# Row maxima of an attention layer: pairs of plain key chunks by a difference and a Relu on ScalarE; two small steps moved

### Which function is being tuned?

```python
B, S, D = 2, 2048, 256; H, DK = 16, 64
q, k, v = shape(x @ wq), shape(x @ wk), shape(x @ wv)          # heads of 64
scores = einsum('bhqd,bhkd->bhqk', q, k) + position_bias
attn = softmax(scores, axis=-1)
out = einsum('bhqk,bhkd->bhqd', attn, v) @ wo
```

### What was edited?

For queries of one tile, two plain chunks of keys that lie side by side and have the same far bias become a pair. The first piece of a pair multiplies by the difference of their keys, and ScalarE writes its positive part to `twin`; the second piece multiplies by the even chunk, and VectorE takes the maximum of its sum with `twin`, as max(a, b) = a + relu(b - a). Pairs come right after the first piece of a group, so that their first pieces fall on a period's first step; 14 pairs stand among the 64 pieces of a batch and pair of heads. VectorE writes the key differences `kd` when it makes the low parts of the keys. `far_rows` goes from VectorE to ScalarE, and `low_output` from the rest of step 10 to the head of that step's period on VectorE.

```diff
-def piece_of(u):
-    return u // KC, u % KC
+def piece_plan(c):
+    pairs, rest = [], []
+    for t in range(QT):
+        i = QT * c + t
+        rest += [(t, kc, "near") for kc in range(KC) if mixed(i, kc)]
+        for far in (False, True):
+            plain = [kc for kc in range(KC) if not mixed(i, kc) and (4 * kc - i >= 2) == far]
+            for even in (0, 2):
+                if even in plain and even + 1 in plain:
+                    pairs += [(t, even, "less"), (t, even, "pair")]
+                    plain = [kc for kc in plain if kc not in (even, even + 1)]
+            rest += [(t, kc, "single") for kc in plain]
+    return rest[:1] + pairs + rest[1:]
...
+        twin = ew16[:, 0, 0, :].bitcast(f32).rearrange("p (h n) -> p h n", h=2)
+        kd = ew16[:, 0, 1, :].rearrange("p (b n k) -> p b n k", b=B, n=2)
...
             def piece(G, g, u):
-                t, kc = piece_of(u)
+                t, kc, way = piece_of(c, u)
+                keys = kd[:, b, kc // 2, :] if way == "less" else kh[b][:, 512 * kc:512 * kc + 512]
...
+            def far_rows(pair, buf):          # on ScalarE
+                for h in range(2):
+                    nc.scalar.activation(eq[64 * h:64 * h + 32, buf, :].rearrange("p (t q) -> p t q", q=128),
+                                         rowc[64 * h:64 * h + 32, 0:QT].unsqueeze(2).broadcast_to((32, QT, 128)), ACT.Copy,
+                                         scale=farv[64 * h:64 * h + 32, 0, bass.ds(2 * pair + h, 1)]).then_inc(far_set, 1)
+            def rise_of_piece(G, g, u):
+                if piece_of(g % CHUNKS, u)[2] == "less":
+                    act.wait_ge(pre_ready, G * PIECES + u + 1)
+                    nc.scalar.activation(twin[:, :, :], pre[:, :, :], ACT.Relu).then_inc(pre_used, 2)
...
                 for n in range(0, STEPS, 2):  # ScalarE
+                    g, s, _ = step_of(n)
+                    ahead, u = piece_at(s)
+                    rise_of_piece(i * SLOTS + g + ahead, (g + ahead) % SLOTS, u)
                     for m in (n + 2, n + 3):
                         bands = probs(i, m, bands)
...
+                if f in (5, 7):               # VectorE, in low()
+                    even = kh[b][:, QC * (t - 1):QC * t]
+                    nc.vector.scalar_tensor_tensor(kd[:, b, t // 2, :], bank, 1.0 / W_UNIT, even, ALU.mult, ALU.subtract).then_inc(kd_v, 1)
...
+                if way == "less":             # VectorE, in piece_max()
+                    return
                 dve.wait_ge(pre_ready, G * PIECES + u + 1)
-                if near:
+                if way == "pair":
+                    nc.vector.memset(tick[0:1, u:u + 1], 0.0)
+                    for h in range(2):
+                        nc.vector.tensor_tensor_reduce(pre[:, h, :], pre[:, h, :], twin[:, h, :], 1.0, NEG, ALU.add, ALU.max,
+                                                       mpart[:, c, h, t, kc:kc + 1, 0]).then_inc(pre_used, 1)
+                elif way == "near":
...
-                    if s == 4 and g == 0:     # VectorE; now the same on ScalarE
-                        dve.wait_ge(st_ready, i * STEPS + 2)
-                        far_rows(i, 1)
-                    if s == 4 and g == SLOTS - 1:
-                        dve.wait_ge(st_ready, i * STEPS + (SLOTS - 1) * TT)
-                        far_rows(i + 1, 0)
...
-                    if s == LOW_AT:
-                        low_output(G)
...
                 for n in range(0, STEPS, 2):  # VectorE
+                    if n % TT == LOW_AT:
+                        low_output(i * SLOTS + n // TT)
                     next_maximum(n)
                     bands = band(i, n + 2, bands)
```

More of the change, by code:

```diff
@@ L79, with piece_of @@
 SQ = 16
-def piece_of(u):
-    return u // KC, u % KC
+def piece_plan(c):
[11 more added lines that the diff above has]
+    return rest[:1] + pairs + rest[1:]
+def piece_of(c, u):
+    return piece_plan(c)[u]
 def jobs_of(g):
@@ L233, in layer @@
         lo_v = sem("lo_v")
+        kd_v = sem("kd_v")
         v_a = sem("v_a")
@@ L491, in piece @@
                     last = nc.tensor.matmul(pre[:, h, :], qh[b][64 * h:64 * h + 64, at:at + 128],
-                                            kh[b][64 * h:64 * h + 64, 512 * kc:512 * kc + 512], start=True, stop=True)
+                                            keys[64 * h:64 * h + 64, :], start=True, stop=True)
                 last.then_inc(pre_ready, 1)
@@ L579, in _ @@
             pe.wait_ge(hi_a, 8)
+            pe.wait_ge(kd_v, 2)
             for u in range(PIECES):
@@ L589, in _ @@
             pe.wait_ge(set_pool, 2)
-            pe.wait_ge(set_v, 14)
+            pe.wait_ge(set_v, 15)
             with pe.Fori(0, PAIRS) as i:
@@ L599, in next_piece @@
                         pe.wait_ge(hi_a, (i * B + g // CHUNKS + 1) * 8 + 8)
+                        pe.wait_ge(kd_v, (i * B + g // CHUNKS + 1) * 2 + 2)
                     piece(i * SLOTS + to, to % SLOTS, u)
@@ L776, in _ @@
                 high(0, f, st[:, f % 4, :], 0)
+            for u in range(PIECES):
+                rise_of_piece(0, 0, u)
             max_row(0)
@@ L781, in _ @@
                 probs(0, n, 0)
+            for u in range(AHEAD):
+                rise_of_piece(1, 1, u)
             with act.Fori(0, PAIRS) as i:
@@ L791, in rest @@
                         split_weights(i + 1)
+                    if s == 4 and g == 0:
+                        act.wait_ge(st_ready, i * STEPS + 2)
+                        far_rows(i, 1)
+                    if s == 4 and g == SLOTS - 1:
+                        act.wait_ge(st_ready, i * STEPS + (SLOTS - 1) * TT)
+                        far_rows(i + 1, 0)
                     if s == INV_AT:
@@ L939, in piece_max @@
                     dve.wait_ge(m_col, G)
-                near = mixed(QT * c + t, kc)
+                if way == "less":
+                    return
                 dve.wait_ge(pre_ready, G * PIECES + u + 1)
-                if near:
+                if way == "pair":
[4 more added lines that the diff above has]
+                elif way == "near":
                     nc.vector.memset(tick[0:1, u:u + 1], 0.0)
@@ L1017, in _ @@
             nc.vector.memset(eq[:, :, :], 0.0).then_inc(set_v, 1)
+            nc.vector.memset(mpart[:, :, :, :, :, :], NEG).then_inc(set_v, 1)
             nc.vector.tensor_copy(sel[:, :], rowc[0:4, SEL:ROWS]).then_inc(set_v, 1)
@@ L1024, in _ @@
                 normalise(b, b, y, b)
-            dve.wait_ge(set_v, 14)
+            dve.wait_ge(set_v, 15)
             dve.wait_ge(set_pool, 1)
```

### Where does the old version spend its time?

One profiled execution on the slowest core, in us unless ns is written; L12 is line 12 of the kernel. 1 busy time (PEld: TensorE's weight loads), 2 busy tenths in 40 slices (PEclk: granted clock), 3 DMA queues, 4 the chain that ended last, 5 costly groups with the idle time before them and its releaser, 6 DMA issues.

```text
span 3308.8 us, 57387 instructions
## 1 busy us (share of the span) xinstructions
PE 2882.7 (87%) x18988; PEld 1081.7 (33%) x18988; DVE 2202.1 (67%) x4237; ACT 1389.3 (42%) x1786; POOL 2277.0 (69%) x1033
## 2 busy tenths in 40 slices
PE   3599989998999999998999899999999999974756
PEld 1233333333333333332333333333333333322323
DVE  5566666666666676666666666667676666666676
ACT  2144444444444444443444444444444444433433
POOL 0188877887888788887888778878887788860000
PEclk9699999999999999999999999999999999996878
DMA  6000000000000000000000000000000000001000
GB/s 151 17 1 2 1 14 6 2 1 2 18 2 1 1 18 1 2 2 18 1 1 1 1 18 1 2 1 18 1 2 1 18 1 2 1 26 52 1 26 26
DMA packets 45643, 38.36 MB, mean 12 GB/s; under 512 B 21318, under 2 KB 43846, under 8 KB 45046
## 3 DMA queue, kind: packets, MB, share of 16 engines
q1 hardware_dynamic: 45302, 34.13, 3.9%
HBM read 29.17 MB, written 11.34 MB: 12 GB/s over the span
## 4 chain that ended last, share of the span: by engine, by line
PE 65%; DVE 15%; issue 14%; ACT 2%; DMA 1%; SPq 1%; DVEq 1%; ACTq 0%; POOL 0%; POOLq 0%
PE po L509 21%; PE st L480 18%; PE pre L491 7%; PE st L689 5%; PE pm L448 4%; DVE mpart L948 3%; PE pm L539 3%; PE pm L454 3%; DVE st L965 3%; DVE pre L945 2%; PE pm L518 1%; ACT qk L721 1%; DVE o L983 1%; DMA t_scratch<-w_scratch 1%; DVE eq L910 1%
## 5 line engine op out<-in xcount | busy, mean ns | idle before, releaser
L420 POOL TENSOR_TENSOR acc<-acc,prob 128x1024 f32<-128x1024 f32 x896 | 2117.1, 2363 | 509.3 <-ACT prob L740 467.7
L740 ACT ACTIVATE prob<-st 128x1024 f32<-128x1024 f32 x1026 | 1020.0, 1023 | 1332.7 <-DVE st L965 803.6
L948 DVE TENSOR_REDUCE mpart<-pre 128x2 f32<-128x1024 f32 x686 | 839.0, 1223 | 470.4 <-PE pre L491 468.9
L509 PE MATMUL po<-prob,v 128*64 128x512 f32 x4096 | 1003.9, 611 | 0.0
L480 PE MATMUL st<-qk 64*128 64x512 f16 x6156 | 847.1, 381 | 5.8 <-ACT prob L740 3.1
L945 DVE CUSTOM_DVE_ANT_0 pre<-pre,tab 128x512 f32<-128x512 f32 x718 | 483.3, 714 | 213.8 <-issue 213.5
L491 PE MATMUL pre<-qk 64*128 64x512 f16 x2090 | 412.3, 391 | 124.2 <-DVE mpart L948 80.0
L480 PEld LDWEIGHTS st<-qk 64*128 64x128 f16 x6156 | 303.0, 95 | 321.0 <-issue 19.7
L480 PE MATMUL st<-eq,ek 64*128 64x512 f16 x2052 | 394.0, 381 | 0.0
L509 PEld LDWEIGHTS po<-prob,v 128*64 128x64 f32 x4096 | 249.8, 136 | 440.2 <-issue 362.8
L491 PEld LDWEIGHTS pre<-qk 64*128 64x128 f16 x2090 | 101.0, 93 | 619.0 <-issue 286.8
(11 more groups left out here) (132 smaller groups left out, 2134.4 us busy)
## 6 DMA issues: line engine op xcount, KB each, us to landing
t_scratch<-w_scratch SPq DMA_DIRECT2D x2, 3072.0 KB
inv_r<-inv SPq DMA_DIRECT2D x260, 1.0 KB, 1.7
y<-x SPq DMA_DIRECT2D x2, 2048.0 KB, 11.1
qk<-x SPq DMA_DIRECT2D x2, 2048.0 KB, 12.4
out<-qk SPq DMA_DIRECT2D x2, 2048.0 KB, 7.5
w<-w_pairs SPq DMA_DIRECT2D x9, 384.0 KB, 3.8
t2f<-t_scratch SPq DMA_DIRECT2D x9, 384.0 KB, 4.5
t<-t_scratch SPq DMA_DIRECT2D x8, 384.0 KB, 3.3
```

Source lines behind the costliest of these rows:

```text
L420: nc.gpsimd.tensor_tensor(acc[g % 2][:, :, :], a, prob[:, n % RING, :, :], ALU.add).then_inc(sum_p, 1)
L509: last = nc.tensor.matmul(po[64 * h:64 * h + 64, :], v[:, g // CHUNKS, j, 64 * h:64 * h + 64], prob[:, n % RING, h, :], start=(s == 0), st ...
L740: nc.scalar.activation(prob[:, n % RING, :, :], st[:, 2 * (n % 2):2 * (n % 2) + 2, :], ACT.Exp).then_inc(exp_done, 1)
L948: nc.vector.reduce_max(mpart[:, c, :, t, kc, 0], pre[:, :, :], AX.X).then_inc(pre_used, 2)
```

### How fast was the old version?

| What | Before |
|---|---|
| Device time, median of 3 runs | 3314.45 us (3311.6 to 3314.49) |
| The profiled execution, its span | 3310.56 us, 3308.8 us |
| TensorE (PE) busy | 2882.7 us (87%) |
| GpSimd (POOL) busy | 2277.0 us (69%) |
| VectorE (DVE) busy | 2202.1 us (67%) |
| ScalarE (ACT) busy | 1389.3 us (42%) |
| Mean granted TensorE clock | 0.952 |
| Chain that ended last | PE 65%, DVE 15%, issue 14%, ACT 2% |

### Faster or slower?

Change in run time: -1.7%.

| What | Before | After |
|---|---|---|
| Device time, median | 3313.02 us (4 runs) | 3256.01 us (3255.6 to 3257.03, 4 runs) |
| Ratio | | 0.9829, 95% interval 0.9812 to 0.9846 |
| The profiled execution's span | 3308.8 us | 3253.8 us |
| Mean granted TensorE clock | 0.952 | 0.960 |

What follows compares the result with a forecast made beforehand. The prediction took TensorE (87% busy) as the bound, its holes in the loop ending mostly on VectorE. Its terms, 63 + 45 - 50 = 58 us less, gave 3256 us, with a range of 3175 to 3345 us.

Steps and rivals of the forecast that it cites:

- Far rows: Two VectorE operations ahead of a piece whose bank TensorE needs, 3.9 us sixteen times; moving them saves about 63 us.
- Output part first: Output's low part put ahead of the period's first piece on VectorE: half of TensorE's 92.8 us of waits saved, 45 us.
- Pairs: Pair reductions on VectorE and Relus on ScalarE: 165 us less VectorE work, mostly off the path, but net 50 us lost.
- the longer second step: A pair's whole 1.71 us falls there, 0.49 us above a plain piece, delaying Exps and next scores: 63 us lost.
- the relief of VectorE on the first steps: VectorE, free on the first steps of pairs, should give some 13 us back.
- crowded near pieces: Near pieces, now crowded in the group's second half, were said to take as much as they did.

### Why the total came out as forecast, and none of its three terms did

The total, 3256 us forecast and 3256.0 measured, is right by luck: one term was nearly twice too large, one was credited for nothing, and one had the wrong sign, and the errors cancel.

**The main cause.** A pair of heads is worked in eight groups, called first to eighth here. TensorE bounds the loop, and it stood wherever VectorE was held by something long while a piece of the row maxima (the product that VectorE reduces) lay in the one buffer `pre`. The change takes that away in two ways: the far rows (`far_rows`, two small operations) left VectorE (alone 34 us), and the first piece of a pair of key chunks is emptied by ScalarE's Relu, so that VectorE can be held without TensorE standing (alone 35 us; 22 to 25 us on top of the other two moves, or 31 us against the same order of pieces without the Relu). In the changed kernel TensorE's waits for VectorE and ScalarE in the loop fell from 197.9 to 142.7 us, by 55.2 us, and the profiled span fell by 55.0 us. With the far rows alone, and with the pairs alone, these waits fell by only 21 and 18.5 us; TensorE's busy time fell by 7 and 9 us too, more than half of it in the eighth group in the one case and in the fourth in the other, where the granted clock no longer fell.

**Far rows: right mechanism, nearly twice too large.** The forecast took 16 equal holes of 3.9 us, 63 us, by putting the two operations' own 2.4 us down as TensorE's hole, with a slow stretch behind each. Moving the far rows alone gave 34 us: 3.1 us in the eighth group of each pair of heads, near the 3.9, but only some 1.0 us in the first, besides the turn of the loop. In the eighth group the two operations took 3.16 to 3.17 us and TensorE stood 1.9 us in every pair of heads, but its granted clock fell in only five of the eight (0.96 over the group, 42.5 us long) and stayed at 1.00 in three (40.9 us); without the far rows there the group took 38.75 us, so a hole cost 3.7 us or 2.1 us. In the first group, in the pair looked at, the two operations took 1.78 us, TensorE had a projection's 1.40 us of matrix work in the meantime, and it waited only 0.64 us at a later piece. The step that failed is the count: one hole, with the clock fallen behind it, was looked at and multiplied by all sixteen places.

**Output part first: 45 us credited, none there.** The low part of the output (`low_output`) was moved ahead of a piece on VectorE. The forecast named the right trade (the wait moves to the next piece); the step that failed is its guess that half of the 92.8 us would be saved. The move alone measured 3317.83 us, ratio 1.0008 (0.9997 to 1.0019). TensorE's 92.8 us of waits for the output part went, and its waits for the pieces rose from 102.0 to 181.9 us. The seventh group gained 1.66 us, where the output part no longer stood behind the bias table of the next pair of heads, and the eighth and the first 0.5 and 0.2 us; four other groups gave that back, 2.2 us together.

**Pairs: 50 us of loss forecast, a gain measured.** The costs were sized well: 0.713 + 0.142 us for each of a pair's two reductions and 1.016 us for the Relu, against 0.71, 0.14 and 1.03 forecast. The step that failed is that the longer second step would hold the Exps, 63 us: TensorE's wait for an Exp rose only from 3.1 to 16.5 us, of which 6.7 us came with the two moves before any pair, and 12.2 us of waits for the Relu came with the pairs. And the relief of VectorE on the first steps was put at 13 us, where its largest piece had not been seen: the low part of the weights of the next pair of heads holds VectorE for 2.56 us in the fourth group, TensorE stood 2.63 us for it, and a Relu there cuts that to 0.40 us. On top of the two moves the pairs took that group from 42.5 to 40.6 us, which over eight pairs of heads is 15 of their 22 to 25 us. Two runs bear on the cause. With the new order but without the Relu the kernel took 3287.0 us and the 2.63 us were back. It was also 6.5 us slower than with the old order, but nearly all of that lies in the third and the seventh group, where VectorE still wrote the key differences; so these runs show a price of the key differences, for which the forecast had no term, and little sign of a loss by crowded near pieces. With pairs in the first query chunk alone, 4 of 14, the fourth group kept its whole gain, so it is the place of a pair of chunks and not the number of pairs that pays there. The total of that kernel was 3279.8 us, no better than without pairs: the third and the seventh group took 0.8 us more each, where the key differences (0.69 us) stood ahead of a reduction (TensorE waited 1.10 us for it in the third group, 0.50 us without them), and the first took 1.1 us more, 0.7 of it at the turn of the loop.

What stays open: the rest of the pairs' gain beside the fourth group, 7 to 9 us, was not traced to single places. The far rows and the pairs, each alone, add to 69 us, and 57 are there together with the output part. By the lengths of the groups the first group gives back some 0.7 us beside the Relus, and the output part some 0.5 us in groups where the pairs had gained; no kernel with the pairs and the far rows but the old output part was run.

### What carries over to other kernels?

Where one engine is the bound, list its waits by place in the loop before crediting a saving: the same move was worth 3 us in one group and 1 us in another, and 255 us less work on the helper engine bought 57 us, in four of the eight groups. With a single buffer between two engines, look for the helper's longest other operation and let another engine empty the buffer at that very place. A wait that is cut by moving its producer forward in an in-order queue counts as moved, not as saved, until a run of that move alone shows otherwise.

### What did the runs show of the hardware that was not expected?

Some VectorE operations that read and write SBUF took much longer in the loop, where GpSimd runs its additions of 2.36 us, than ahead of it. The line for each gives the shortest, median and longest of its durations in ns; the weights' low part and the far rows, before:

```profile
L903 DVE SCALAR_TENSOR_TENSOR wl<-w,wh x9: 959/2560/2561, 23.8 to 2751.6; 128x768 f16<-128x768 f32 x9
```

```profile
L910 DVE TENSOR_SCALAR eq<-rowc,farv x34: 474/478/2658, 67.8 to 2939.5; 32x512 f16<-32x512 f32 x34
```

The one run of the weights' low part at 23.8 us, ahead of GpSimd's first addition (138.9 us), is the 959 ns; in the loop it is 2560 ns. The reductions out of PSUM, with one operand in SBUF, have a mean of 713 to 716 ns. The far rows on ScalarE took 703 to 716 ns each time, without such long ones, so the move shortened the work as well as taking it off VectorE. The Trainium skill, "SBUF — State Buffer", section "Who interferes with whom", has a VectorE instruction with two SBUF inputs contend with a GpSimd instruction that reads SBUF, and one with at most one SBUF input outside the two-port modes not; the trace agrees, 959 against 2560 ns for the first and 713 to 716 ns for the second, though no run here stopped GpSimd to show it alone. The far rows read one tile from SBUF and still took up to 2658 ns beside a median of 478; why, no run here shows.

A hole in TensorE's work did not always cost its clock, even in one execution. In the kernel before, TensorE stood 1.9 us in the eighth group of each of the eight pairs of heads; the group's granted clock was 0.96 in five of them and 1.00 in three. In the fourth group, with the hole of the weights' low part, it was 0.96 in four and 1.00 in four; in the kernel with the new order and no Relu, with the same hole, 0.96 in three and 1.00 in five. In the kernel before, the values behind the fourth group's hole of 2.63 us took 2.70 to 3.05 us where it fell (granted clock 0.63 over the longest) and 1.94 us where it did not.

At the turn of the loop TensorE's first piece came 0.8 to 3.5 us late, with no releaser in the trace, in every kernel here, and it differed from turn to turn of one execution; the mean over seven turns lay between 1.7 and 2.6 us. So a difference of a microsecond in the first group says little by itself.
